# Interpolated rows of x: gathered in pairs by indirect DMA instead of summed on TensorE with hat weights

### What is the reference?

```python
# first layer: linear interpolation of x along its last axis (512 neurons), at places given by cond
ix = (cond + 1.0) * 0.5 * (L - 1)                  # L = 512
x0 = floor(ix); w1 = ix - x0; w0 = 1.0 - w1
i0c, i1c = clip(int(x0), 0, L - 1), clip(int(x0) + 1, 0, L - 1)
x = x + w0 * take(x, i0c) + w1 * take(x, i1c)      # x: (8, 256, 512), cond: (8, 512)
# second layer: x is the drive of 256 time steps of a 4-stage Runge-Kutta scan of q and p (512 neurons each)
i_couple = tanh(q) @ coupling.T                    # coupling: (512, 512)
dq = q - q ** 3 / 3.0 - p + drive + i_couple + bias
dp = 0.08 * (q + 0.7 - 0.8 * p)
...
x = x + q_of_every_step
```

### What does the change do?

The host lays out, beside x, a table x_pairs whose row i holds row i of x (256 time steps) and row i+1 after it. Every partition computes its own place and row number for its four neurons, and GpSimd issues four indirect DMAs, one for each chunk, that bring 128 rows of 2 KB into SBUF. ScalarE forms (near share) x (near row) + bias, VectorE (far share) x (far row) - x with the sign turned, and VectorE adds the two. The products with hat weights and the broadcast load are gone. The identity matrix is now loaded first on SyncE's queue and the condition vector first on ScalarE's, x is split by chunks instead of by time, and the conversion of the coupling matrix stays between the drive and its folds.

```diff
         @block.sync
-            sp.dma_start(place[:], cond.broadcast_to([P, N])).then_inc(cond_loaded, 16)
-            sp.dma_start(neuron[:], neuron_of).then_inc(cond_loaded, 16)
-            for h in range(NB):
-                sp.dma_start(x_t[:, :, steps(h)], x[:, :, steps(h)]).then_inc(x_loaded[h], 16)
+            sp.dma_start(eye[:], identity).then_inc(eye_loaded, 16)
+            for b, cs in sets:
+                sp.dma_start(x_t[:, cs], x[:, cs]).then_inc(x_loaded[b], 16)
             sp.dma_start(coup[:], coupling).then_inc(coup_loaded, 16)
         @block.scalar
-            act.dma_start(eye[:], identity).then_inc(eye_loaded, 16)
-            act.dma_start(start[:], cond_of).then_inc(small_loaded, 16)
-            act.dma_start(bias_t[:], bias).then_inc(small_loaded, 16)
+            act.dma_start(start[:], cond_of).then_inc(start_loaded, 16)
+            act.dma_start(bias_t[:], bias).then_inc(bias_loaded, 16)
...
-            for k in range(NC - 1):
-                a.activation(weight[:, k], place[:], ACT.Abs, bias=neuron[:, k:k + 1], scale=-1.0).then_inc(distance_ready, 1)
...
+            act.wait_ge(share_ready, 2)
+            act.wait_ge(biased, 1)
+            for c in range(NC):
+                act.wait_ge(pair_loaded[c], 16)
+                a.activation(near_x[:, c], pair_x[:, c, :T], ACT.Identity, scale=near[:, c:c + 1], bias=bias_t[:, c:c + 1]).then_inc(near_ready, 1)
         @block.tensor
             stay_warm(WARM_UP)
-            for h in range(NB):
-                pe.wait_ge(x_loaded[h], 16)
-                for k in range(NC):
-                    pe.wait_ge(weight_ready, k + 1)
-                    for c in range(NC):
-                        m = t.matmul(mixed[h][:, c], weight[:, k, P * c:P * (c + 1)], x_t[:, k, steps(h)], start=c == k == 0, stop=c == k == NC - 1)
-                m.then_inc(mix_ready, 1)
         @block.gpsimd
+            pool.wait_ge(row_ready, 1)
+            for c in range(NC):
+                g.indirect_dma_start(pair_x[:, c], None, x_pairs, bass.IndirectOffsetOnAxis(row[:, c:c + 1], 0)).then_inc(pair_loaded[c], 16)
             pool.wait_ge(eye_loaded, 16)
             for scale in OWN_SCALES[OWN_BY_ACT:]:
                 e = g.tensor_scalar(own_eye[scale][:], eye[:], scale, None, ALU.mult)
         @block.vector
+            dve.wait_ge(start_loaded, 16)
+            v.tensor_scalar(place[:], start[:], 1.0, 0.5 * (N - 1), ALU.add, ALU.mult).then_inc(place_ready, 1)
+            dve.wait_ge(place_ready, 1)
+            v.tensor_scalar(place[:], place[:], 0.0, float(N - 1), ALU.max, ALU.min).then_inc(place_ready, 1)
+            dve.wait_ge(place_ready, 2)
+            v.tensor_scalar(rounded[:], place[:], -0.5, WHOLE, ALU.add, ALU.add).then_inc(place_ready, 1)
+            dve.wait_ge(place_ready, 3)
+            v.tensor_scalar(row[:], rounded[:], WHOLE, None, ALU.subtract).then_inc(row_ready, 1)
+            v.scalar_tensor_tensor(far[:], rounded[:], WHOLE, place[:], ALU.subtract, ALU.subtract).then_inc(share_ready, 1)
+            dve.wait_ge(share_ready, 1)
+            v.tensor_scalar(near[:], far[:], 1.0, None, ALU.add).then_inc(share_ready, 1)
...
+            for b, cs in sets:
+                dve.wait_ge(x_loaded[b], 16)
+                for c in range(cs.start, cs.stop):
+                    dve.wait_ge(pair_loaded[c], 16)
+                    v.scalar_tensor_tensor(far_x[:, c], pair_x[:, c, T:], far[:, c:c + 1], x_t[:, c], ALU.mult, ALU.subtract).then_inc(far_ready, 1)
+                    dve.wait_ge(far_ready, c + 1)
+                    dve.wait_ge(near_ready, c + 1)
+                    v.tensor_tensor(drive[:, c], near_x[:, c], far_x[:, c], ALU.subtract).then_inc(drive_ready, 1)
             dve.wait_ge(coup_loaded, 16)
             for b, cs in sets:
                 v.tensor_scalar(coup_half[:, cs], coup[:, cs], -HALF_MAX, HALF_MAX, ALU.max, ALU.min).then_inc(half_ready, 1)
...
-            for h in range(NB):
-                half = slice(h * cells(2) // NB, (h + 1) * cells(2) // NB)
-                dve.wait_ge(biased, 2 + h)
-                dve.wait_ge(mix_ready, h + 1)
-                v.tensor_tensor(drive[:, :, steps(h)], drive[:, :, steps(h)], mixed[h][:], ALU.subtract).then_inc(drive_ready, 1)
-                dve.wait_ge(drive_ready, 2 * h + 1)
-                fold(drive_of[2][:, :, half], drive[:, :, steps(h)], ALU.add).then_inc(drive_ready, 1)
-            dve.wait_ge(drive_ready, 4)
+            for b, cs in sets:
+                dve.wait_ge(drive_ready, cs.stop)
+                fold(drive_of[2][:, cs], drive[:, cs], ALU.add).then_inc(drive_ready, 1)
+            dve.wait_ge(drive_ready, NC + SETS)
             fold(drive_of[4][:], drive_of[2], ALU.add).then_inc(level_ready, 1)
```

More of the change, by code:

```diff
@@ L62 @@
 SHIFT = ALPHA / BETA
+WHOLE = 1.5 * 2.0 ** 23
 def p_step():
@@ L102, with program @@
 ROUNDS = 2
-def program(nc, x, cond, cond_of, bias, coupling, neuron_of, identity, out):
+def program(nc, x, x_pairs, cond_of, bias, coupling, identity, out):
     ctx = ExitStack()
@@ L126, in program @@
         coup_half = sb("coup_half", [P, NC, N], FP16)
-        place = sb("place", [P, N])
-        weight = sb("weight", [P, NC, N])
-        neuron, start, bias_t = (sb(n, [P, NC]) for n in ("neuron", "start", "bias_t"))
+        pair_x = sb("pair_x", [P, NC, 2 * T])
+        near_x, far_x = (sb(n, [P, NC, T]) for n in ("near_x", "far_x"))
+        start, bias_t, place, rounded, far, near = (sb(n, [P, NC]) for n in ("start", "bias_t", "place", "rounded", "far", "near"))
+        row = sb("row", [P, NC], I32)
         eye = sb("eye", [P, P])
@@ L220, in felt_of @@
             return both_of(r, b)[:, 1]
[L223 to L227, removed]
+        start_loaded, bias_loaded, eye_loaded, coup_loaded = (sem(n) for n in (
+            "start_loaded", "bias_loaded", "eye_loaded", "coup_loaded"))
+        x_loaded = [sem(f"x_loaded{b}") for b in range(SETS)]
+        pair_loaded = [sem(f"pair_loaded{c}") for c in range(NC)]
+        place_ready, row_ready, share_ready, near_ready, far_ready = (sem(n) for n in (
+            "place_ready", "row_ready", "share_ready", "near_ready", "far_ready"))
         half_ready, eye_brief_ready, guess_eyes_ready, biased, drive_ready = (sem(n) for n in (
@@ L335, in _ @@
             e.then_inc(own_eyes_ready, 1)
-            act.wait_ge(cond_loaded, 32)
-            act.wait_ge(place_ready, 2)
-            for k in range(NC - 1):
-                a.activation(weight[:, k], place[:], ACT.Abs, bias=neuron[:, k:k + 1], scale=-1.0).then_inc(distance_ready, 1)
             act.wait_ge(start_set, 1)
@@ L655, in axpy @@
                 return v.scalar_tensor_tensor(to, a, scale, b, ALU.mult, ALU.add)
+            dve.wait_ge(start_loaded, 16)
[9 more added lines that the diff above has]
+            v.tensor_scalar(near[:], far[:], 1.0, None, ALU.add).then_inc(share_ready, 1)
+            v.tensor_copy(q[:, :, 0], start[:])
+            v.tensor_scalar(p[:, :, 0], start[:], SHIFT, None, ALU.subtract).then_inc(start_set, 1)
+            v.tensor_copy(of_level[16]["node"][:], start[:].unsqueeze(2).to_broadcast([P, NC, cells(16) + 1])).then_inc(node_ready, 1)
+            dve.wait_ge(start_set, 1)
+            for m in LEVELS:
+                f = v.tensor_scalar(of_level[m]["p_from"][:], p[:, :, 0], 1.0 / P_CELL[m], None, ALU.mult)
+            f.then_inc(start_set, 1)
+            dve.wait_ge(bias_loaded, 16)
+            v.tensor_scalar(bias_t[:], bias_t[:], SHIFT, None, ALU.subtract).then_inc(biased, 1)
             dve.wait_ge(eye_loaded, 16)
@@ L661, in _ @@
             e.then_inc(guess_eyes_ready, 1)
[L663 to L689, removed]
@@ L690, in _ @@
-            f.then_inc(start_set, 1)
             def ahead(some):
                 v.tensor_tensor(force[:, 0][:, :, some], drive[:, :, some], p[:, :, some], ALU.subtract).then_inc(force_ready[0], 1)
-            for h in range(NB):
[L697 to L701, removed]
+            for b, cs in sets:
[6 more added lines that the diff above has]
+                    v.tensor_tensor(drive[:, c], near_x[:, c], far_x[:, c], ALU.subtract).then_inc(drive_ready, 1)
@@ L941, in chunked, with pairs @@
         return np.ascontiguousarray(np.moveaxis(a.reshape(NC, P, *a.shape[1:]), 0, 1))
+    def pairs(a):
+        return np.ascontiguousarray(np.concatenate([a, np.concatenate([a[1:], a[-1:]])], axis=1))
     x, cond = np.asarray(x), np.asarray(cond_2048)
     shared = {"bias": chunked(L1_cond_bias), "coupling": chunked(np.asarray(L1_cond_coupling).T),
-              "neuron_of": chunked(np.arange(N, dtype=np.float32)), "identity": np.eye(P, dtype=np.float32)}
-    maps = [{"x": chunked(x[b].T), "cond": np.ascontiguousarray(cond[b:b + 1]), "cond_of": chunked(cond[b]), **shared}
+              "identity": np.eye(P, dtype=np.float32)}
+    maps = [{"x": chunked(x[b].T), "x_pairs": pairs(x[b].T), "cond_of": chunked(cond[b]), **shared}
             for b in range(CORES)]
```

(2 more changed lines are left out.)

### What did one profiled run look like?

How to read it: one execution, slowest core, us unless ns; L and a number is a source line. 1 busy time by engine, 2 the same in 40 slices (tenths; PEclk the granted TensorE clock), 3 DMA queues, 4 the chain that set the end, 5 groups by cost and what they waited for, 6 DMA issues and landing times. The chain is left out here.

```text
span 104.0 us, 1807 instructions; the slowest of 8 cores (100.5 to 104.0 us)
## 1 busy us (share of the span) xinstructions
PE 72.8 (70%) x647; PEld 59.4 (57%) x647; DVE 67.8 (65%) x178; ACT 40.8 (39%) x106; POOL 8.9 (9%) x42
## 2 busy tenths in 40 slices
PE   5930799947697898991059999856599999132660
PEld 5920799934597697760059896523365798022320
DVE  0079992276806628085993095999886999999360
ACT  1374510031430652486286067867756000172000
POOL 7179800000000000000000000000000000000000
PEclk9998557995555999999755999999999999965555
DMA  1696000000000000000000000000000000000022
GB/s 56 111 308 256 3 0 0 0 0 9 0 0 3 6 0 0 0 6 0 0 0 0 0 0 0 0 6 0 0 0 3 0 6 0 0 0 0 0 101 101
DMA packets 2216, 2.54 MB, mean 24 GB/s; under 512 B 544, under 2 KB 1696, under 8 KB 2080
## 3 DMA queue, kind: packets, MB, share of 16 engines
q1 hardware_dynamic: 1776, 2.36, 7.2%
q10 hardware_dynamic: 432, 0.07, 0.4%
HBM read 1.91 MB, written 0.52 MB: 23 GB/s over the span
## 5 line engine op out<-in xcount | busy, mean ns | idle before, releaser
L560 PE MATMUL sums<-tanh_q,coup 128*128 128x128 f32 x64 | 9.7, 324 | 6.0 <-ACT tanh_q L400 6.0
L450 PE MATMUL mixed<-x_t,weight 128*128 128x128 f32 x64 | 10.1, 335 | 4.9 <-DVE weight L679 4.9
L560 PEld LDWEIGHTS sums<-tanh_q,coup 128*128 128x128 f32 x64 | 9.5, 239 | 6.7 <-ACT tanh_q L400 6.2
L450 PEld LDWEIGHTS mixed<-x_t,weight 128*128 128x128 f32 x64 | 9.9, 250 | 5.2 <-issue 5.2
L353 ACT ACTIVATE tanh_z<-sums 128x128 f16<-128x128 f32 (+2 forms) x8 | 2.3, 291 | 21.3 <-PE sums L457 21.3
L441 PE MATMUL unread<-ones 128*128 128x128 f32 x54 | 8.8, 337 | 1.1 <-POOL ones L629 1.1
L441 PEld LDWEIGHTS unread<-ones 128*128 128x128 f32 x54 | 8.5, 249 | 1.3 <-POOL ones L629 1.1
L576 PEld LDWEIGHTS sums<-tanh_step,coup_half 128*128 128x128 f16 x96 | 5.5, 98 | 3.3 <-DVE tanh_step L788 2.8
L731 DVE TENSOR_TENSOR_SCAN p_z<-keep_z,p_from_z,mixed 128x32 f16<-128x32 f32 (+2 forms) x16 | 3.3, 272 | 6.3 <-PE mixed L457 6.3
L400 ACT ACTIVATE tanh_q<-point 128x512 f32<-128x512 f32 x6 | 3.8, 630 | 9.2 <-DVE point L816 5.2
L576 PE MATMUL sums<-tanh_step,coup_half 128*128 128x128 f16 x96 | 6.4, 219 | 1.0 <-DVE tanh_step L788 1.0
(11 more groups left out here) (159 smaller groups left out, 164.1 us busy)
## 6 DMA issues: line engine op xcount, KB each, us to landing
coup<-coupling SPq DMA_DIRECT2D x1, 1024.0 KB, 8.4
x_t<-x SPq DMA_DIRECT2D x2, 256.0 KB, 6.5
out<-y SPq DMA_DIRECT2D x2, 256.0 KB, 2.1
place<-cond SPq DMA_DIRECT2D x1, 256.0 KB, 3.8
eye<-identity ACTq DMA_DIRECT2D x1, 64.0 KB, 5.0
start<-cond_of ACTq DMA_DIRECT2D x1, 2.0 KB, 3.7
neuron<-neuron_of SPq DMA_DIRECT2D x1, 2.0 KB, 6.1
bias_t<-bias ACTq DMA_DIRECT2D x1, 2.0 KB, 5.9
```

The lines of the kernel that those rows point to most:

```text
L450: m = t.matmul(mixed[h][:, c], weight[:, k, P * c:P * (c + 1)], x_t[:, k, steps(h)], start=c == k == 0, stop=c == k == NC - 1)
L560: t.matmul(into[:, c], coup[:, j, P * c:P * (c + 1)], tanh_q[0][:, h, j], start=c == j == 0, stop=False)
```

### How fast was the old version?

| | |
|---|---|
| time, median of 3 runs | 106.67 us (106.32 to 106.68) |
| time of the profiled execution | 105.79 us |
| its span, slowest core | 104.0 us |
| TensorE matmul busy | 72.8 us (70%), 647 instructions |
| VectorE busy | 67.8 us (65%) |
| ScalarE busy | 40.8 us (39%) |
| GpSimd busy | 8.9 us (9%) |
| HBM read, written | 1.91 MB, 0.52 MB |

### What was predicted before the run?

The prediction took the start's chain through the float32 products to the coarsest drive as the bound: 23.4 to 17.9 us gains 5.5, less 1.1 for crowding and clock, so 106.7 - 4.4 = 102.3 us, range 99.8 to 105.2.

### Faster or slower?

The edit saved 4.4% of the run time.

The changed kernel takes 101.65 us (median, 101.2 to 102.23) against 106.5 us of the kernel before in the same comparison: 4.85 us less, a ratio of 0.956 with a 95% interval of 0.949 to 0.963. The profiled execution's span fell from 104.0 to 99.6 us.

The account below looks back on a forecast made before the run.

Parts of the forecast that it names:

- the float32 products left the chain to the coarsest drive: Kernel start: 10.06 us of float32 products, ending near 21.2 us, set the coarsest drive at 23.4 us; saving reaches end.
- When the row numbers are there: Before the gathers: condition vector lands at about 4.4 us, five tiny VectorE steps make row numbers by about 5.5 us.
- When the gathered rows land: Four 256 KB gathers, priced like the 1 MB coupling load at 8.4 us, put the last pair at 13.9 us.
- What VectorE does behind the landing: After the last pair: two passes 0.8 us, coupling conversion 1.28 us, folds about 1.9 us; coarsest drive at 17.9 us.
- The 1.1 us taken off for crowding and for TensorE's clock: Allowance of about 1.1 us against the 5.5 us gain, for transfers crowding each other and TensorE's low clock.
- The way to a slower kernel: Gathers: about 5 us each serially on GpSimd, last pair near 26, drive about 28, end near 111 us; slower 0.09.

### Why was the prediction right, and where its steps missed?

The time was forecast at 102.3 us, faster, in a range of 99.8 to 105.2 us; it was 101.65 us (0.956 of before, 0.949 to 0.963).

**The main cause: the float32 products left the chain to the coarsest drive.** The prediction said that everything waits for the coarsest drive, that the products set it, and that what the start saves comes off the end. The coarsest drive came 4.41 us earlier (23.43 to 19.02 us on the slowest profiled cores) and the span fell by 4.4 us. The run that shows it left the kernel before as it was and multiplied one quarter of the contraction: the products took 3.75 us instead of 10.06, the coarsest drive came at 18.68 us, and the kernel took 101.51 us, against 105.94 us of the kernel before: a ratio of 0.9585, as the 0.956 with the gathers. The rest of the change is not the cause: with the new order of the identity and condition loads and of VectorE's passes alone, products kept, the kernel took 106.49 us against 105.94 us. Part of the change in the slowest core is that the cores came closer together: the coarsest drive came 2.6 us earlier on the earliest of the eight and 4.5 us earlier on the latest.

**Why 10.06 us of products gave under 5 us.** VectorE's work and the loads stand close behind. With the gathers it waits for the first chunk until 12.0 us and then needs 7.0 us without a long gap to the coarsest drive. With a quarter of the products it is VectorE again, from the coupling's conversion at 14.2 us to the last fold at 18.7 us.

**When the row numbers are there: missed, to the safe side.** The prediction put the condition vector at 4.4 us, from its landing of 3.7 us before, and the row numbers at 5.5 us. It landed in 2.1 us, and the first gather was issued at 3.9 us. Its place as the first load on its queue is enough for that: in the run with the new order alone, which keeps the broadcast load (issued behind the identity), it landed in 1.9 to 2.3 us.

**When the gathered rows land: 0.6 us off, from two errors that nearly cancel.** The prediction took the 8.4 us of the 1 MB coupling load for the four gathers together, and put the last pair at 13.9 us. The first was issued at 3.90 us and VectorE could start on it at 12.01 us; the last was issued at 7.93 us and landed 6.6 us later, at about 14.5 us. That is 10.6 us for the four together instead of 8.4, begun 1.6 us earlier than forecast. The time is in the data and not in the lookup: with plain loads of the same bytes on the same queue the kernel took 101.81 us. It is crowding in good part: with the coupling load held back until the gathers had landed, they took 3.9 to 5.3 us on the slowest core instead of 6.6 to 8.0 (3.5 to 5.3 instead of 4.4 to 8.0 on all eight), but VectorE then waited 4.68 us for the coupling and the kernel took 104.91 us. The Trainium skill, "DMA: Bandwidth & Descriptors", section "Anatomy of one DMA — SWDGE (gpsimd) path", gives about 2.0 us plus bytes at 436 GB/s for one transfer that GpSimd issues, which would be an estimated 2.6 us for 256 KB. The traces agree with that only as a floor, since the shortest landing on any core with the coupling held back was 3.5 us.

**What VectorE does behind the landing: the term that was mis-sized.** The prediction charged only the last chunk's two passes, 0.8 us, then 1.3 us for the conversion of the coupling and 1.9 us for the folds, and had the coarsest drive at 17.9 us. The passes of the four chunks do not hide under the landings, because these bunch (ScalarE took the second, third and fourth chunk without a pause from 13.27 us on): VectorE begins at 12.01 us and ends the fourth chunk at 16.10 us, 4.1 us for eight passes of 0.4 to 0.5 us and their waits. That is 1.6 us behind the last landing instead of 0.8. The coarsest drive came at 19.0 us.

**The 1.1 us taken off for crowding and for TensorE's clock: right total, partly by luck.** The sum had the coarsest drive 5.5 us earlier, and it came 4.41 us earlier. The difference of 1.1 us is the last landing, 0.6 us later than forecast, and VectorE's passes, 0.8 us longer behind it, less 0.3 us that the conversion and the folds were shorter. Crowding was foreseen, but nothing priced the allowance, and VectorE's share of it was not foreseen. No part of it shows as a cost of the clock: over the first guess levels it was 0.64 on the slowest core after the change and 0.51 before, from the coarsest drive to the first tanh of the sweep the path was 0.45 us shorter, and the sweep's first products took 6.49 us at a granted clock of 0.57 instead of 6.00 us at 0.62. With TensorE filled with unread products until 11 us the clock of 11 to 19 us rose from 0.50 to 0.84, the first guess levels stayed at 0.63, and the time was 101.76 us. What those levels would gain at the full clock is not shown.

**The way to a slower kernel**, 5 us of GpSimd for each gather, did not come: on the slowest core GpSimd spends 0.95 to 1.16 us on one, with 0.3 us between. Its price was also added up too low: a last pair at 26 us with 0.8, 1.3 and 1.9 us behind it gives a coarsest drive at 30 us, not 28, and an end near 113 us, not 111.

### What carries over to other kernels?

When a long block leaves the critical path, look for the next chain that ends just behind it, and add all its passes from the moment its data land: here 10.06 us of products went and under 5 us came back, because VectorE and the loads stood close behind. Price a gather by its bytes and by what else is in flight, not by its lookup, and do not hold back a competing load whose data the same engine needs soon after. On several cores, look at how far apart they are as well, for the slowest is what is timed: with the small loads reordered the mean span fell by 0.6 us and the time did not, because the cores spread more. That the gathered kernel spreads less because it depends on fewer and earlier small loads is likely, but was not tested by itself.

### What did the runs show of the hardware that was not expected?

- **VectorE's passes can hold up GpSimd's issue of a gather.** A gather takes GpSimd 0.95 to 1.16 us. In the run with the coupling held back, on core 3, the first one took 2.75 us: VectorE ran its fifteen float32-to-float16 passes from 4.43 to 6.54 us, and the gather ended at 6.66 us, 0.12 us after them. In the changed kernel cores 2 and 5 show the same 2.75 us for their first gather. On core 3 of the changed kernel it is the second gather:

```profile
4.41 1.16 POOL L637 DMA_INDIRECT pair_x<-x_pairs,row  x1 [1.46 <-DVE row L662]
5.83 2.17 POOL L637 DMA_INDIRECT pair_x<-x_pairs,row  x1 [0.27 <-issue]
```

```profile
5.77 2.12 DVE L680 TENSOR_SCALAR guess_eye<-eye 128x128 f16<-128x128 f32 x15
```

  It ended at 8.00 us, 0.11 us after VectorE's passes. Not every gather that meets the passes is held. On core 6 one ran wholly inside them and took 1.01 us, and the passes took 2.28 us together instead of 2.12:

```profile
6.61 1.01 POOL L637 DMA_INDIRECT pair_x<-x_pairs,row  x1 [0.30 <-issue]
```

```profile
6.18 2.28 DVE L680 TENSOR_SCALAR guess_eye<-eye 128x128 f16<-128x128 f32 x15
```

  The Trainium skill, "SBUF — State Buffer", section "A bandwidth-pool intuition that's wrong (but worth ruling out)", describes such a stall as a lock that ends about 115 ns after VectorE does; the 0.11 and 0.12 us of the held gathers agree. What decides whether a gather is held was not found. In the changed kernel it cost nothing that shows: the three cores with a held gather had the coarsest drive at 18.25 to 18.63 us, the other five at 18.2 to 19.0 us.
- **A small load is slow when others are ahead of it, and differently on each core.** The 2 KB of neuron numbers took 3.9 to 6.6 us from issue on the eight cores of the kernel before and 4.5 to 8.4 us with the identity put ahead of the broadcast. The 2 KB condition vector took 3.2 to 6.2 us behind the 64 KB identity on its queue; first on its queue it took 2.0 to 2.6 us in the changed kernel, and 1.9 to 2.3 us in the kernel before with only the order of the loads and passes changed.
- **The same products took different times from core to core.** The sweep's first products, 32 matmuls in the rows, took 5.3 to 6.6 us on the eight cores of the changed kernel, and with a quarter of the interpolation products 5.2 to 6.7 us; before, they took 5.5 to 6.0 us. They help to decide which core is the slowest: with a quarter of the interpolation products it was one with 6.48 us, though another core had its coarsest drive 0.6 us later. What sets them was not tested.
